# Filler products on constants into an item's own PSUM bank, at fourteen places of TensorE's stream

### What is the reference?

```python
x = L0_attn_inputs                                   # (2, 1024, 128), float32
x = x + layernorm(attention_block(layernorm(x)))     # the opening
x = x + layernorm(network(layernorm(x)))             # four layers
return x

def attention_block(inputs):     # 16 heads of 8, with a cluster affinity
    x = layernorm(inputs) * g + b
    q, k, v = x @ Wq, x @ Wk, x @ Wv
    qb, kb = softmax(q @ Whq), softmax(k @ Whk)       # 32 clusters per head
    logits = q @ k.T / sqrt(8) + 0.1 * (qb @ kb.T)
    x = softmax(logits) @ v @ Wo + inputs
    return x + relu(layernorm(x) @ W1 + b1) @ W2 + b2

def network(x):                  # L = 4, 16 query heads on 4 key heads of 64
    for l in range(4):
        h = rms(x, ln1_w[l])
        q, k, v = rope(h @ wq[l]), rope(h @ wk[l]), h @ wv[l]
        x = clip(x + softmax(q @ k.T / 8 + causal) @ v @ wo[l], -100, 100)
        h = rms(x, ln2_w[l])
        comb = top-2 weights of softmax(h @ wr[l])    # 8 experts
        x = clip(x + sum(comb[e] * ((silu(h @ wg[l, e]) * (h @ wu[l, e])) @ wd[l, e])), -100, 100)
    return x
```

### Which lines change?

At fourteen items TensorE first makes a number of products of two constants (`identb`, 128 x 128, by `maskq[1]`, up to 512 columns, both bfloat16) into the bank that the item itself is about to write. The item's own first product starts the bank anew, so nothing of them is left. So that the bank is free when they are made, the wait for the bank comes ahead of them and the waits for the item's data behind them. `FILLERS` has the items and the numbers: 79 products in all. A key of the network is (kind of item, layer, head, part), or the norm's or half's number for `T` and `G`; `("T", 0, 0)` is the opening's.

```diff
@@ -402,6 +402,8 @@
 
 OPENING_SLACK = {"vector": 620, "tensor": 170, "sync": 920, "scalar": 100, "gpsimd": 780}
 OPENING_LEAD = {"J": 78000, "Nm": -74000, "T": -2700, "TC": 11600, "Na": -1100, "D": 28600, "Tb": 500, "Nb": -3300, "TK": 56000, "H": -3400, "HN": -30600, "VT": 2100, "HM": -99300, "S": 400, "Ni": 45100, "C": 1200, "M": 300, "HR": -36000, "JR": 500}
+FILLERS = {("T", 0, 0): 6, ("J", 0, 0): 5, ("P", 0, 2, 2): 4, ("V", 0, 0, 2, 0): 9, ("P", 1, 0, 0): 8, ("P", 1, 2, 0): 2, ("P", 2, 0, 0): 8,
+           ("P", 2, 2, 0): 2, ("P", 3, 0, 0): 4, ("T", 13): 2, ("P", 3, 1, 2): 15, ("J", 3, 0): 4, ("T", 14): 8, ("G", 6): 2}
 TABLES = {"Nd": "root", "Zd": "root", "Ge": "exp", "HE": "exp", "S": "exp", "Si": "silu"}
 NARROW = "VD"
 PORT = ("K", "Wb", "R", "Zb", "X", "Nb", "Zr")
@@ -1454,6 +1456,7 @@
         N_W1 = 16 * 2
         N_W2 = 16 * (2 * L + 2 + MCH + 2)
         N_AW = 16 * (5 + GQ)
+        N_CS2 = 3 + 2 * E - 1 + 4
 
 
         @block.gpsimd
@@ -1948,8 +1951,12 @@
                     ins.then_inc(s_lg, 1)
                 elif what == "T":
                     p, s = i
+                    read(("T", p, s))
+                    if (p, s) == (0, 0):
+                        t_.wait_ge(s_cs2, N_CS2)
+                        for _ in range(FILLERS["T", p, s]):
+                            mm(columns(pair("T", p, s), 0), identb[:, :], maskq[1][:, :], start=True, stop=True)
                     t_.wait_ge(s_hn, 2 * p + s + 1)
-                    read(("T", p, s))
                     for t in range(NT):
                         ins = nc.tensor.transpose(pair("T", p, s)[:, t * P:(t + 1) * P], feat[:, s, t * P:(t + 1) * P], ident[:, :])
                     ins.then_inc(s_tt, 1)
@@ -2123,6 +2130,10 @@
                 else:
                     t_.wait_ge(s_mc, head_at(l, n) + 1)
 
+            def fill(bank, *item):
+                for _ in range(FILLERS.get(item, 0)):
+                    mm(bank, identb[:, :], maskq[1][:, 0:bank.shape[1]], start=True, stop=True, skip_group_check=True)
+
             def multiply(dst, high, low, w0, w1, xhs, xls, start, stop):
 
                 mm(dst, high[:, w0:w1], xhs, start=start, stop=False, skip_group_check=True)
@@ -2132,9 +2143,10 @@
             def project(l, n, w):
                 k = kind_of(l)
                 g, b, dst = GROUP[k][n], ROW[k][n], banks[BANK[k]["P", n, w]]
+                vacant(l, ("P", n, w))
+                fill(dst[:, :], "P", l, n, w)
                 t_.wait_ge(s_wsl, 3 * l + 3)
                 t_.wait_ge(s_nl, 4 * l + (1 if k and w else b) + 1)
-                vacant(l, ("P", n, w))
                 high, low = wah[:, g, :], wal[:, g, :]
                 if k == 0:
                     xs = slice(b * CH, (b + 1) * CH)
@@ -2187,8 +2199,9 @@
 
             def turn_maximum(l, n):
                 k, u = kind_of(l), head_at(l, n)
+                vacant(l, ("J", n))
+                fill(banks[BANK[k]["J", n]][:, :], "J", l, n)
                 t_.wait_ge(s_mr, maxima_taken(l, n))
-                vacant(l, ("J", n))
                 nc.tensor.transpose(banks[BANK[k]["J", n]][0:GQ * QT[k], 0:P], mxq[:, u % 2, 0:GQ * QT[k]], ident[:, :]).then_inc(s_jt, 1)
 
             def scores2(l, n, t, kt):
@@ -2223,9 +2236,10 @@
                 g = GROUP[k][n]
                 if t == 0 and kt == 0:
                     t_.wait_ge(s_vs, 4 * l + (4 if k else 2 * ROW[0][n] + 2))
-                t_.wait_ge(s_ex, x + 5)
                 if kt == 0:
                     output_free(l, n, t)
+                    fill(psO[T % 2][:, 0:3 * P], "V", l, n, t, kt)
+                t_.wait_ge(s_ex, x + 5)
 
                 for e in range(2):
                     for h in range(GQ):
@@ -2300,7 +2314,6 @@
                 elif what == "T":
                     q = i[0]
                     l, w, b, n, _ = network_norm(q)
-                    t_.wait_ge(s_nm, q + 1)
                     if w:
                         z_vacant(l, 3 * b)
                     elif l:
@@ -2309,6 +2322,8 @@
                         opening_read()
                     else:
                         t_.wait_ge(s_dx1, HALVES)
+                    fill(turned_bank(q)[:, :], "T", q)
+                    t_.wait_ge(s_nm, q + 1)
                     turn(turned_bank(q), norm_space(q), n).then_inc(s_nt, 1)
                 elif what == "W":
                     project_values(*i)
@@ -2330,9 +2345,10 @@
 
                     g = i[0]
                     l, b = divmod(g, HALVES)
+                    z_vacant(l, 3 * b + 1)
+                    fill(banks[z_bank(3 * b + 1)][:, :], "G", g)
                     t_.wait_ge(s_wsl, 3 * l + 3)
                     t_.wait_ge(s_nl, 4 * l + 2 + b + 1)
-                    z_vacant(l, 3 * b + 1)
                     for k in range(width(l) // P):
                         ts = slice(b * CH + k * P, b * CH + (k + 1) * P)
                         o, w = banks[z_bank(3 * b + 1)][:, k * 2 * E:(k + 1) * 2 * E], wrp[:, :, :].rearrange("p a e -> p (a e)")
```

### What does the profiler show before the change?

One profiled execution on the slowest core, in us unless ns is written; L12 is line 12 of the kernel. 1 busy time (PEld: TensorE's weight loads), 2 busy tenths in 40 slices (PEclk: granted clock), 3 DMA queues, 4 the chain that ended last, 5 costly groups with the idle time before them and its releaser, 6 DMA issues.

```text
span 1534.4 us, 34468 instructions; the slowest of 8 cores (1517.2 to 1534.4 us)
## 1 busy us (share of the span) xinstructions
PE 1382.7 (90%) x13404; PEld 955.3 (62%) x13404; DVE 1055.5 (69%) x1889; ACT 877.1 (57%) x1578; POOL 802.3 (52%) x642
## 2 busy tenths in 40 slices
PE   4899999788999999898999999898999999976976
PEld 3455455446666787566666787566666787644655
DVE  6776777567759755776859765778859756566734
ACT  5277667877554756546454756547354656343753
POOL 5243000053766995254666995254676995223861
PEclk9799999889999999999999999999999999987987
DMA  3456203052423202573423202573523202624202
GB/s 103 71 115 133 39 2 57 13 128 60 115 55 86 57 3 79 147 169 86 89 48 88 57 3 71 153 171 86 112 46 73 52 3 69 169 80 96 57 2 63
DMA packets 94418, 119.16 MB, mean 78 GB/s; under 512 B 22360, under 2 KB 62720, under 8 KB 94256
## 3 DMA queue, kind: packets, MB, share of 16 engines
q1 hardware_dynamic: 94000, 116.88, 32.7%
q10 hardware_dynamic: 256, 0.07, 0.0%
HBM read 47.70 MB, written 2.33 MB: 33 GB/s over the span
## 4 chain that ended last, share of the span: by engine, by line
PE 66%; DVE 11%; ACT 6%; DMA 6%; issue 4%; POOL 3%; SPq 3%; DVEq 0%; ACTq 0%; POOLq 0%
PE psA L2233 12%; PE psA L2211 8%; PE psA L2212 7%; PE psA L2180 6%; PE psA L1982 4%; PE psA L2000 4%; PE psA L2128 4%; PE psA L2011 3%; PE psA L2294 3%; PE psA L2129 3%; PE psA L2130 3%; PE psA L2257 2%; DMA qs<-mrow 2%; DVE mxp L2578 2%; DVE psA L2575 2%
## 5 line engine op out<-in xcount | busy, mean ns | idle before, releaser
L1770 ACT ACTIVATE prob<-psA 128x512 f32<-128x512 f32 x480 | 266.6, 594 | 229.9 <-PE psA L2212 184.3
L1548 POOL TENSOR_TENSOR xw<-xw,prob 128x512 f32<-128x512 f32 x284 | 368.7, 1298 | 47.8 <-ACT prob L1770 11.1
L2233 PE MATMUL psA<-prob,vv 128*32 128x128 f32 x7680 | 256.2, 278 | 9.1 <-DVE inner L2689 4.7
L2233 PEld LDWEIGHTS psA<-prob,vv 128*32 128x32 f32 x7680 | 206.3, 111 | 51.7 <-issue 36.9
L2211 PE MATMUL psA<-qs,ks 128*128 128x512 f32 x480 | 212.2, 442 | 17.6 <-DMA qs<-mrow 13.7
L2180 PE MATMUL psA<-ks,qs 128*128 128x512 f32 (+3 forms) x624 | 193.2, 397 | 12.7 <-DVE mxq L2575 4.4
L2212 PE MATMUL psA<-qs,ks 128*128 128x512 f32 x480 | 191.3, 399 | 0.0
L1548 POOL TENSOR_TENSOR xw<-prob 128x512 f32<-128x512 f32 x92 | 119.0, 1295 | 133.1 <-ACT prob L1770 105.0
L2478 DVE TENSOR_REDUCE mxp<-psA 128x1 f32<-128x1024 f32 x128 | 152.7, 1220 | 48.9 <-PE psA L1982 47.6
L1579 POOL TENSOR_TENSOR el<-est,eh 128x512 fp32r<-128x512 f32 x56 | 73.0, 1311 | 213.7 <-ACT eh L1839 213.3
L2531 DVE RECIPROCAL rden<-psA 128x128 f32<-128x128 f32 x104 | 99.2, 954 | 110.0 <-PE psA L2248 98.6
(11 more groups left out here) (228 smaller groups left out, 2423.8 us busy)
## 6 DMA issues: line engine op xcount, KB each, us to landing
qs<-qt SPq DMA_DIRECT2D x96, 256.0 KB, 4.6
rbp<-rab SPq DMA_DIRECT2D x112, 192.0 KB, 3.5
spread<-routing_weights SPq DMA_DIRECT2D x48, 256.0 KB, 3.9
est<-in_L_ffn_wg SPq DMA_DIRECT2D x56, 128.0 KB, 2.4
est<-in_L_ffn_wu SPq DMA_DIRECT2D x56, 128.0 KB, 2.9
ed<-in_L_ffn_wd SPq DMA_DIRECT2D x56, 128.0 KB, 3.0
qs<-qs SPq DMA_DIRECT2D x24, 256.0 KB, 5.1
qst<-thi SPq DMA_DIRECT2D x24, 128.0 KB, 2.6
```

The costliest lines, as they stand in the source:

```text
L1548: g.tensor_tensor(total, before, prob[:, x % PLACES, :], ALU.add).then_inc(s_su, 1)
L1770: act(prob[:, x % PLACES, :], psS[:, x % 2, :], ACT.Exp, scale=float(HD) ** -0.5).then_inc(s_ex, 1)
L2233: ins = mm(psO[T % 2][h * QD:(h + 1) * QD, e * P:(e + 1) * P], vv[:, kt, v0:v0 + QD], prob[:, x % PLACES, h * P:(h + 1) * P], start=(kt == ...
```

### How fast was the old version?

| | before |
|---|---|
| median of 3 runs | 1538.64 us |
| the profiled execution | 1536.22 us, span 1534.4 us |
| cores in that execution | 1517.2 to 1534.4 us |
| mean granted clock of TensorE, by core | 0.945 to 0.955 |
| TensorE busy | 1382.7 us (90%) |
| VectorE, ScalarE, GpSimd busy | 1055.5 us (69%), 877.1 us (57%), 802.3 us (52%) |
| chain that ended last | TensorE 66%, VectorE 11%, ScalarE 6%, DMA 6%, issue 4%, GpSimd 3% |

### What was expected?

The prediction took TensorE as the bound, busy 90% of the span. It summed +8 - 3 + 1.5 - 8, about -1.5 us, to 1537 us, between 1527 and 1547, with 0.93 for within 2%.

### What happened to the run time?

The kernel now needs 0.55% more time.

| | before | with the fillers |
|---|---|---|
| median | 1538.65 us (7 runs) | 1543.93 us (7 runs) |
| fastest run | 1533.19 us | 1543.33 us |
| ratio of the comparison | | 1.0055, 95% interval 1.0041 to 1.0070 |
| the profiled execution, its span | 1536.22 us, 1534.4 us | 1544.64 us, 1542.9 us |
| mean granted clock, by core | 0.945 to 0.955 | 0.952 to 0.957 |

The change makes the kernel 0.55% slower, 8.5 us (6.3 to 10.8 us): 1538.65 us times the ratio less one. The ratio leaves disturbed runs out, so it isn't the quotient of the two medians.

The account below looks back on a forecast made before the run.

Parts of the forecast that it names:

- the net price of the fillers that follow a wait: First projections of layers 1 and 2, projections of layer 3: fillers add 8 us, 3 us let go for steadier clock behind.
- the gain from a steadier clock: Fillers inside waits spare half-clock dips behind them; four of seven counted on, at 2 us each, 8 us won.
- which wait ends last: Layers 1 and 2's first projection (4.03 us), layer 3's fifteen-filler projection (6.90 us): bank and data waits are the same.
- the price of these fillers: Fillers of 8, 8, 4 and 15 products start only after the wait, at 0.23 us each: 8 us added.
- the 3 us of the prediction: Let go from the 8 us added, because fuller stretches behind those fillers keep the clock up.
- that the turns' banks were free: Layer 3's last norm's turn (3.69 us wait), the opening's first turn, both maxima turns: data awaited, bank free, so fillers work.
- the values' nine fillers: Fillers of the values stand behind another reader and add 1.5 us.
- some seventy microseconds of short waits: The span's rest besides TensorE's 90% busy time, mostly near the boundaries of layers.
- The way named to a slower kernel: No dip spared, all 79 fillers on the path at 0.23 us, some at half clock: 1558 us; slower by over 2%: 0.04.

### Why was the prediction wrong?

The forecast was 1537 us, 1.5 us faster and so no change to speak of. The kernel became slower, clear of noise, by 8.5 us (6.3 to 10.8). Two terms of the sum failed: the net price of the fillers that follow a wait was put at 5 us and was 9 to 11 us, and the gain from a steadier clock was put at 8 us and was not there.

**The main cause.** Thirty-five of the 79 fillers stand ahead of four projections, behind the wait for the bank, and that wait is the one that ends last. So they don't fill a wait, they follow it. With the fifteen ahead of layer 3's projection alone the kernel was 6.5 us slower (4.0 to 8.9), and with the twenty ahead of the first projections of layers 1, 2 and 3 alone 4.6 us (2.3 to 6.9). Their sum, 11.1 us, accounts for the loss of 8.5 us within the intervals. With the fifteen written into another bank that was free already, ahead of the wait, it was 1.4 us (-1.1 to +3.7), and the scores that follow started 18.3 us behind the wait, as before (18.2 us), where the fifteen behind the wait made it 21.9 to 22.9 us: it is the place that costs.

**Right: which wait ends last.** The prediction read from the rows that the bank of these projections is held by the very reader that ends the wait, the norm's second half (4.03 us) and the rotation (6.90 us). In the trace after, the same two lines of VectorE end the idle time ahead of the fillers, after 3.90 us and 9.46 us, and nothing of the wait is used.

**Wrong: the price of these fillers.** The prediction took 0.23 us for each, the full clock's distance from one product to the next, 8 us in all, and let 3 us go, since fuller stretches would hold the clock. But behind waits of 4 to 9.5 us the half clock, 0.43 us from one product to the next, covers most of them: the fifteen start at it, and in layer 1 the clock fell within 0.6 us of the first filler. The trace of core 4 shows 2.48, 3.01, 1.05 and 5.98 us for 8, 8, 4 and 15 fillers, 12.5 us, so 0.36 us each; only the four behind a wait of 2 us took 0.26 us each. The fillers sit through half clock that the useful products would have sat through, and those follow later. What came back for it, the 3 us of the prediction, was about right: on core 4 the products behind the fillers are late by 1.5 us in layer 1, 2.5 us in layer 2 and 5.2 us in layer 3, 9.2 us in all, 3.3 us less than the fillers took (what the four of layer 3 cost is gone by the long wait behind them). The two runs together say 11 us. The term was 5 us.

The Trainium skill, TensorE: Matmul & The Clock Gate, in the section "What's actually happening", has it that the slow clock is the default and that activity lifts it. By that rule, work put behind a wait is itself the slow work, and the trace agrees: the fifteen begin at the half clock, and the projections behind them run 0.23 us apart. The same page's section "Wait — 56ns, not 53.3ns?" gives 426.7 and 215.7 ns from start to start for 512 columns; here it is 0.43 us at half clock, and 0.22 us or 0.23 us at full clock.

**Wrong: the gain of 8 us.** The prediction counted on four of seven dips spared, 2 us each. The 27 fillers of the turns and the router alone gave -0.6 us (-2.8 to +1.7), and the two pairs ahead of the third heads' first projections in layers 1 and 2 alone +0.5 us (-3.1 to +4.0). The traces show why a spared dip was worth little here:

- A dip spared gives its time only where the products behind it are what the rest waits for. With the change and before, core 4 starts the projection that opens this stretch of layer 3 at 1376.35 us. The products for the values then ended at 1382.65 us with the change, at full clock, and at 1385.10 us before, partly at half; yet the rotation read its bank at 1391.37 and 1391.17 us, and TensorE's wait grew from 6.90 to 9.46 us. The 2.5 us won were given back as idle time.
- Where the products do lead, only a part arrives. With the fifteen behind the wait the projection's products ran at full clock, and the thirteenth started 2.44 us behind the first for 3.85 us before; but the scores behind them came 17.4 us after the projection for 18.2 us. In between stand VectorE, GpSimd, ScalarE and a transfer: the scores started 2.2 us behind ScalarE's copy of the maxima, and that copy 1.34 us behind an operation of GpSimd, at either clock.
- The dips aren't the same from core to core. From 690 to 700 us the granted clock was 0.80 on core 4 before, but between 0.66 and 1.00 on the eight cores, 0.89 on average; with the change it was again between 0.66 and 1.00, 0.90 on average. The dip that the prediction read from one core was not there to be spared on the others.

**Wrong, without a price: that the turns' banks were free.** The prediction counted the first turn of the maxima among the sites whose bank is free. It waits for the reader of its bank as well as for its data; its fillers began 1.9 to 2.3 us into the wait, and the turn came some 1.5 us later. The wait for the rotation behind it took that up: with the fillers of the turns alone the next projection started 5.13 us behind the last scores, and 5.21 us before. The four fillers ahead of that projection, in the full change, follow another wait for the rotation and put 1.33 us in.

**About right: the values' nine fillers.** They were priced at 1.5 us, behind another reader. In the trace they took 2.99 us, while the idle time ahead of them was 2.77 us for 3.88 us, so the values start 1.9 us later. No run has them alone; all fillers but the fifteen cost 4.0 us (1.5 to 6.5), no more than the twenty first ones alone, so what is left of the others nets to about nothing.

**A number misread.** The prediction calls the rest of the span, besides TensorE's 90%, some seventy microseconds of short waits. It is 1534.4 - 1382.7 = 151.7 us. No term of the sum hangs on it.

**The other side.** The way named to a slower kernel was that no dip is spared and all 79 fillers lie on the path, 1558 us. The cause measured is a milder form of it: 35 of them lie on the path, and no gain makes up for it.

**Left open.** With the fifteen alone the kernel lost 6.5 us, while the traces show 3.7 to 4.6 us in the stage where they stand; the interval begins at 4.0 us, so the rest may be noise. The change also puts the wait for the bank ahead of the waits for data at every item, and no run has that order without fillers. With four fillers left it cost 0.5 us (-3.1 to +4.0) and with 27 it cost nothing that could be measured, so it isn't the main cause, but a microsecond or two of it isn't excluded.

### What carries over to other kernels?

Before a filler is put into an item's own bank, look at what frees the bank: where the bank's last reader also ends the wait, the filler only follows it, mostly at the half clock, and costs most of its time. Put ahead of the wait, through a bank that is free already, the same fillers cost nothing that could be told from noise; but they won nothing either, since they ended 3.5 to 4.7 us before the wait did and the clock fell again. Whether fillers that last until the wait ends would win is not shown. They can only where TensorE's next products, not another engine or a transfer, are what the end waits for. Ask of a dip in the clock whether all cores show it before it is priced.

### What did the runs show of the hardware?

Fillers of 512 columns behind waits of 2.0 to 9.5 us took 0.36 us each on average on core 4, and fourteen recorded ones that followed right on other products took 3.19 us, 0.22 us from start to start. Behind fifteen such fillers and 3.5 to 4.7 us of idle time the granted clock was at 0.50 when the next products started, or within 0.5 us of it, on all eight cores. A higher mean clock went with a longer time: 0.952 to 0.957 with all the fillers, against 0.945 to 0.955 before. One operation of VectorE (`ks<-rab,ks`, 64x512) took 0.69 us by itself and 1.72 us where it started 0.1 us behind one of GpSimd's of 1.26 us.
